# Every fourth target one-hot of the edge weight matrix made by GpSimd

## The diff under test

For n = 3, 7, 11, ..., 219 the target one-hot of chunk n is written by GpSimd, in place of VectorE. GpSimd waits for the same ring slot to be free as VectorE does, and TensorE waits for GpSimd's semaphore as well, in those 55 chunks. VectorE makes all other one-hots as before.

```diff
-    RING = 8
+    RING, EVERY = 8, 4
...
+        other_members = sem("other_members_ready")
...
             nc.gpsimd.memset(zero[:], 0.0).then_inc(zero_ready, 1)
+            for n in range(EVERY - 1, NCHUNK, EVERY):
+                after(pool, chunks, 1 + n - RING + 1 if n >= RING else 0)
+                nc.gpsimd.tensor_scalar(member[:, n % RING, :], c.iota[:, 0:P], c.chunk_target[:, n:n + 1], None, ALU.is_equal
+                                        ).then_inc(other_members, 1)
...
                 after(dve, chunks, 1 + n - RING + 1 if n >= RING else 0)
-                nc.vector.tensor_scalar(member[:, n % RING, :], c.iota[:, 0:P], c.chunk_target[:, n:n + 1], None, ALU.is_equal)
+                if n % EVERY != EVERY - 1:
+                    nc.vector.tensor_scalar(member[:, n % RING, :], c.iota[:, 0:P], c.chunk_target[:, n:n + 1], None, ALU.is_equal)
...
                     pe.wait_ge(zeroed, (owner >> 2) + 1)
+                    pe.sem_inc(tiles_awaited, 1)
+                if n % EVERY == EVERY - 1:
+                    pe.wait_ge(other_members, n // EVERY + 1)
                     pe.sem_inc(tiles_awaited, 1)
                 pe.wait_ge(one_hots, n + 1)
```

## What the kernel has to compute

```python
def _L0_gnn_ref(x, nnz_weight, bias, edge_index):
    row, col = (edge_index[0], edge_index[1])
    W = jnp.zeros((OUTDIM, INDIM), dtype=nnz_weight.dtype).at[row, col].add(nnz_weight)
    return x @ W.T + bias
...
x = x + _L0_gnn_ref(_layernorm(x, axis=-1), edge_weight, L0_gnn_bias, edge_index)
```

## The kernel as it stood

| What | Value |
|---|---|
| median of 3 runs | 1832.44 us (1832.16 to 1838.05) |
| profiled execution: its time, its span | 1827.89 us, 1825.4 us |
| mean granted TensorE clock | 0.942 |
| busy over the whole span: PE, DVE, ACT, POOL | 1522.9, 1180.6, 558.9, 670.6 us |
| `build_weights`, first DVE start to last PE start | 219.3 to 335.2 us |
| in its stretch 252 to 268 us: PE, DVE, POOL busy | 14.26, 16.00, 0.00 of 16.00 us |

### Profiler output for the unedited kernel

One profiled execution on the slowest core, in us unless ns is written; L12 is line 12 of the kernel. 1 busy time (PEld: TensorE's weight loads), 2 busy tenths in 40 slices (PEclk: granted clock), 3 DMA queues, 4 the chain that ended last, 5 costly groups with the idle time before them and its releaser, 6 DMA issues. The chain is left out here.

```text
span 1825.4 us, 24810 instructions
## 1 busy us (share of the span) xinstructions
PE 1522.9 (83%) x6797; PEld 905.9 (50%) x6847; DVE 1180.6 (65%) x3023; ACT 558.9 (31%) x1605; POOL 670.6 (37%) x824
## 2 busy tenths in 40 slices
PE   1579898999955999999966748989888989679997
PEld 0244476545542444444435635656555656345554
DVE  8669899599560111111116839988888888479895
ACT  3585420011111000000002116666666666311110
POOL 4000000111012566666304357777767776000000
PEclk9999999999957999999997979999999999789999
DMA  8000000321128666666122112111222133200001
GB/s 322 1 1 0 1 1 1 139 64 36 37 74 316 209 224 212 208 209 212 32 80 88 52 58 58 57 56 56 49 52 52 58 50 44 110 9 12 35 23 43
DMA packets 61209, 152.58 MB, mean 84 GB/s; under 512 B 15737, under 2 KB 26992, under 8 KB 60982
## 3 DMA queue, kind: packets, MB, share of 16 engines
q0 software_dynamic: 22960, 58.07, 11.9%
q1 hardware_dynamic: 23718, 71.25, 10.7%
q10 hardware_dynamic: 14432, 22.16, 3.6%
HBM read 116.83 MB, written 34.43 MB: 83 GB/s over the span
## 5 line engine op out<-in xcount | busy, mean ns | idle before, releaser
L1103 PE MATMUL hidden_ps<-ixing_and_expert_weights,token_turned 128*128 x544 | 237.8, 596 | 0.2
L1426 POOL DMA_INDIRECT left_of_edge<-left_rows,gather_index x200 | 192.6, 963 | 86.6 <-issue 47.2
L1062 POOL DMA_INDIRECT edge_rows<-edge_row,source_i x160 | 189.0, 1181 | 48.8 <-issue 48.8
L1529 ACT ACTIVATE edge_value<-left_of_edge,edge_value 128x64 f32<-128x64 f32 x800 | 195.8, 336 | 0.1
L1177 DVE TENSOR_TENSOR expert_hidden<-hidden_ps,expert_bias 128x512 f32<-128x512 f32 x17 | 11.8, 691 | 258.9 <-PE hidden_ps L1103 258.9
L1103 PEld LDWEIGHTS hidden_ps<-ixing_and_expert_weights,token_turned 128*128 128x128 f32 x544 | 102.7, 191 | 123.5 <-issue 123.5
L610 PE MATMUL chunk_fields<-high_one_hot,low_one_hot 125*128 125x440 f32 x320 | 127.8, 558 | 21.2 <-ACT high_one_hot L542 19.6
L901 PE MATMUL node_product<-mix,ixing_and_expert_weights 128*128 128x512 f32 x320 | 138.9, 593 | 1.9 <-PEq L99 1.9
L1461 DVE TENSOR_REDUCE slot_best<-score_spread_ps 128x4 f32<-128x512 f32 x200 | 136.6, 684 | 4.5 <-PE score_spread_ps L1586 4.3
L1432 POOL TENSOR_TENSOR weighted_message<-leaky_message,att_rows 128x1024 f32<-128x1024 f32 x50 | 117.5, 2350 | 16.1 <-DVE leaky_message L1469 14.7
L1601 PE MATMUL message_ps<-left_of_edge,ident 128*128 128x256 f32 x400 | 122.8, 390 | 0.0
(11 more groups left out here) (347 smaller groups left out, 2611.1 us busy)
## 6 DMA issues: line engine op xcount, KB each, us to landing
ixing_and_expert_weights<-in_L_ffn_w SPq DMA_DIRECT2D x8, 4096.0 KB, 16.4
expert_weight<-in_L_ffn_w POOLq DMA_DIRECT2D x8, 2048.0 KB, 8.9
token_rows<-zeros SPq DMA_DIRECT2D x17, 512.0 KB, 7.4
slot_token<-token_rows ACTq DMA_DIRECT2D x17, 512.0 KB, 3.6
expert_rows<-expert_result ACTq DMA_DIRECT2D x17, 512.0 KB, 2.7
x_nodes<-in_x SPq DMA_DIRECT2D x9, 512.0 KB, 8.5
out<-x_nodes SPq DMA_DIRECT2D x9, 512.0 KB
expert_bias<-in_L_ffn_b SPq DMA_DIRECT2D x8, 512.0 KB, 17.4
```

What stands on the lines that cost most here:

```text
L1062: pool.indirect_dma_start(out=edge_rows, in_=c.edge_row[:, j, :], in_offset=None, out_offset=bass.IndirectOffsetOnAxis(ap=c.edge_address[: ...
L1103: ins = pe.matmul(hidden_ps[:, j, cols], token_turned[:, j, k, :], weight1[:, buffer, k, cols], start=(k == 0), stop=(k == KT - 1))
L1426: pool.indirect_dma_start(out=left[:, j, k, :], out_offset=None, in_=left_rows, in_offset=bass.IndirectOffsetOnAxis(ap=index[:, j, k:k + 1 ...
L1529: ins = nc.scalar.mul(value[:, j % B2, k, h, 0:HW], left[:, j, k, h * HW:(h + 1) * HW], value[:, j % B2, k, h, HW:HW1])
```

## Expected

The prediction took VectorE to bound the weight-matrix stage. For 55 one-hots, a 0.29 us stall each against 0.20 us saved summed to +5 us, thus about 1837 us, between 1822 and 1851 us.

## Measured

New time over old: 0.9868, so faster.

The changed kernel takes 1808.68 us (median of 4 runs, 1805.52 to 1813.82), the kernel before 1832.30 us (4 runs, 1830.55 to 1838.05). The ratio is 0.9868, with an interval of 0.9835 to 0.9902: 1.3% faster, some 24 us (18 to 30), where 5 us slower was forecast.

A forecast was written before the change was run, and what follows sets the result against it.

The forecast's parts named there:

- VectorE bounds the stage and TensorE could follow a faster one: Weight-matrix stage: eight chunks take VectorE 4.16 us and TensorE 3.72 us, so TensorE could follow a faster VectorE for a while.
- TensorE's extra wait: Weight-matrix stage: TensorE's added wait in every fourth chunk should hide, since the ring lets GpSimd run ahead; no size given.
- GpSimd's operation holds VectorE up: Weight-matrix stage: each of 55 GpSimd one-hots stalls VectorE about 0.29 us, against 0.20 us saved: +5 us.
- The row that the stall was argued from: Four VectorE one-hots needing about 0.87 us took 2.78 us beside a 2.34 us GpSimd operation, ending about 0.6 us after it.
- The stage lies between barriers: Weight-matrix stage: what it gains or loses should reach the kernel's end nearly whole; no separate size given.
- The other side: Weight-matrix stage: GpSimd doesn't stall VectorE, pitch falls to 0.47 us, kernel ends 11 us earlier, 1821.5 us; chance of faster 0.22.

## Afterwards

### Why the prediction was wrong

The main cause of the measured gain is the place of VectorE's attention loop in its program, some 800 us behind the code that was changed. Before, VectorE waited 15.4 us in five jumps back to the loop's start, TensorE waited with it and its granted clock fell (0.50 from 1227 to 1233 us, behind the first of them); after, these waits are 1.3 us and the attention stage takes 456.5 in place of 473.9 us. With 55 mere semaphore increments put in ahead of the loop, the one-hots still on GpSimd, the stage took 474.4 us and the kernel 1828.41 us, 0.9988 of the time before; with the loop shifted alone, all one-hots still on VectorE, the stage took 455.7 us and the kernel 1818.24 us, 13.5 us less than before although the increments cost some 5 us. What moving the one-hots is worth by itself is 4 to 4.7 us, read from its own stage.

Point by point:

- *VectorE bounds the stage and TensorE could follow a faster one.* Right. VectorE's four chunks went from 2.08 to 1.88 or 2.09 us, TensorE's gap ahead of every eight chunks shrank from about 0.4 to 0.2 or 0.3 us, and the stage became 4 us shorter. TensorE's extra wait did hide: it waited for GpSimd nowhere in that stage.
- *GpSimd's operation holds VectorE up, each time for 0.29 us, which is more than the 0.20 us saved: +5 us.* That it holds VectorE up was right, the size wrong, and with it the sign. With 53 of the 55 GpSimd one-hots left out the stage was 5.3 us shorter, so one costs VectorE 0.10 us, in the timeline of the changed kernel either nothing or some 0.21 us. The step that failed was to take the stall for nearly as long as the operation. The operation turned out longer still (0.98 us), and VectorE worked through most of it; how much of the 0.98 us is GpSimd's own waiting for VectorE was not separated. 55 x (0.10 - 0.20) is -5.5 us; the profiles show 4 to 4.7 us. The row that the stall was argued from, four one-hots behind GpSimd's long product, was read nearly right (they ended 0.7 us after it, not 0.6), but it did not carry over to the shorter operation.
- *The stage lies between barriers, so what it gains or loses is the change of the whole kernel.* This is the step that missed the most. Nothing of the stage's own work reached the attention stage (474.4 us with the place undone, 473.9 before), but the diff also made VectorE's program 55 instructions shorter, and the code behind it has a loop with five jumps back, whose waits went from 15.4 to 1.3 us. The sum had no term for it, and it was worth 17.4 us in the attention stage. The sign was there to read before: a wait of 15.4 us in five pieces, put down to "issue", in front of the first operation of a loop with five jumps back.
- *The other side: no stall, 11 us earlier.* With 53 of GpSimd's 55 operations left out the stage was 9.3 us shorter than before, so this bound held for the stage. The kernel came out 13 us below the time given for it, 1821.5 us, but not in this way: the place of the loop did it. The range stated, 1822 to 1851 us, began just above this time.

The two effects add up: 3.3 us for the one-hots with the place undone (1831.69 - 1828.41; the interval of this ratio takes in 1), and 18 us for the place (13.5 and the 4.8 us that the increments cost), 21 us in all, against 24 us (18 to 30) measured.

### What to carry to other kernels

A change that adds or removes instructions moves all code behind it on that engine, and here a loop of 312 instructions lost by it a wait of some 3 us at every jump back; before a small difference is put down to the edit, compare the stages that were not edited, and look for "issue" waits ahead of the first operation of a loop. To separate the two, put the same number of idle instructions back behind the edit, where the engine waits anyway, and time that. And when one engine stalls another, count the stall at the victim: here it was 0.10 us in the mean, for an operation of the other of 0.98 us.

### What the runs showed of the hardware

- The stage lost more than the waits: 17.4 us for 14.1 us of waits. Behind the first jump TensorE, which had stood still for 3.01 us, was granted 0.50 from 1227 to 1233 us, the lower of the two levels in this trace, 0.50 and 1.00. That the clock makes up the difference is likely, but was not tried apart; with the loop 30 instructions further on the waits came to 19.4 us, and yet the stage was not longer (473.0 us).
- Beside a busy VectorE, GpSimd took 0.98 us in the mean (0.62 to 1.31 us) for a one-hot of 128 columns with one input, more than the 0.61 us of its two-input product of 256 columns.
- GpSimd's one-hot gets in the way of VectorE's (float16 in, float32 out, a scalar of each row): VectorE lost 0 or 0.21 us beside one GpSimd operation of 0.98 us, 0.10 us in the mean. Behind GpSimd's long product of 2.35 us, four of the same VectorE operations took 2.79 us in place of an estimated 0.87, before and after. It looks as if the long product held VectorE up to its end and the one-hots did not, as far as GpSimd's recorded spans, which are rough, can tell; why they differ, no run here shows.
